# Cross-attention with a low-rank feed-forward on 8 cores: batches in pairs, 64-row logit products, centred rows of V

**Profiler page.** How to read it: one execution, slowest core, us unless ns; L and a number is a source line. 1 busy time by engine, 2 the same in 40 slices (tenths; PEclk the granted TensorE clock), 3 DMA queues, 4 the chain that set the end, 5 groups by cost and what they waited for, 6 DMA issues and landing times.

```text
span 97.6 us, 2072 instructions; the slowest of 8 cores (94.8 to 97.6 us)
## 1 busy us (share of the span) xinstructions
PE 84.2 (86%) x513; PEld 57.7 (59%) x513; DVE 80.3 (82%) x171; ACT 55.4 (57%) x115; POOL 49.2 (50%) x57
## 2 busy tenths in 40 slices
PE   2964299986889999998949999999999999979980
PEld 2831296755658465586333344788888587946870
DVE  2165576999999899999999999999899870399890
ACT  0070467997989989996489854504453634522300
POOL 4400255740588998963547257089365223736400
PEclk9999999999999999999999999999999999999999
DMA  0798999985100000009300000000000000000005
GB/s 19 208 175 245 331 304 328 218 244 171 44 0 0 3 0 0 0 0 295 141 3 0 0 0 0 3 7 0 0 0 0 0 0 7 3 0 0 0 25 197
DMA packets 3107, 7.25 MB, mean 74 GB/s; under 512 B 468, under 2 KB 980, under 8 KB 2840
## 3 DMA queue, kind: packets, MB, share of 16 engines
q1 hardware_dynamic: 3096, 7.12, 25.5%
HBM read 6.59 MB, written 0.52 MB: 73 GB/s over the span
## 4 chain that ended last, share of the span: by engine, by line
PE 56%; DVE 14%; issue 11%; DMA 8%; ACT 2%; SPq 2%; POOL 2%; DVEq 1%; ACTq 0%; POOLq 0%
PE ps_kl L644 11%; DMA vo_sb<-vo_w 8%; PE ps_m L526 7%; PE ps_q L551 6%; PE ps_qt L567 6%; PE ps_kt L512 4%; PE ps_q L661 3%; PE ps_kl L661 3%; DVE x_in L851 2%; PE ps_o L573 2%; DVE sum_q L901 2%; PE ps_m L573 2%; DVE neg_max_q L884 2%; PE ps_kl L502 2%; POOL x_stack L400 1%
## 5 line engine op out<-in xcount | busy, mean ns | idle before, releaser
L408 POOL TENSOR_TENSOR qn<-eq,rec_q 128x512 f32<-128x512 f32 x16 | 16.9, 1056 | 14.5 <-DVE rec_q L905 10.9
L742 ACT ACTIVATE ek<-ps_kl,neg_max_k 128x512 f32<-128x512 f32 x16 | 11.0, 686 | 1.8 <-DVE neg_max_k L867 1.6
L512 PE MATMUL ps_kt<-ident,ek 128*128 128x128 f32 x64 | 10.8, 295 | 1.2 <-ACT ek L742 1.1
L867 DVE TENSOR_REDUCE neg_max_k<-ps_kl 128x1 f32<-128x512 f32 x16 | 10.8, 675 | 0.9 <-PE ps_kl L502 0.8
L769 ACT ACTIVATE qT<-ps_qt 128x512 f32<-128x512 f32 x15 | 8.9, 597 | 3.8 <-PE ps_qt L567 3.8
L512 PEld LDWEIGHTS ps_kt<-ident,ek 128*128 128x128 f32 x64 | 8.0, 150 | 5.2 <-issue 4.1
L901 DVE TENSOR_REDUCE sum_q<-eq 128x8 f32<-128x512 f32 x16 | 10.6, 664 | 0.0
L567 PE MATMUL ps_qt<-ident,qn 128*128 128x128 f32 x64 | 9.8, 276 | 0.0
L750 ACT ACTIVATE ekT<-ps_kt 128x512 f32<-128x512 f32 x15 | 8.9, 596 | 1.5 <-PE ps_kt L512 1.3
L567 PEld LDWEIGHTS ps_qt<-ident,qn 128*128 128x128 f32 x64 | 7.5, 141 | 3.1 <-issue 2.2
L502 PE MATMUL ps_kl<-c_stack,WkT_hi 128*128 128x512 f32 x16 | 8.1, 509 | 1.2 <-ACT WkT_hi L724 0.8
(11 more groups left out here) (169 smaller groups left out, 198.7 us busy)
## 6 DMA issues: line engine op xcount, KB each, us to landing
vu_sb<-v_t SPq DMA_DIRECT2D x1, 1024.0 KB, 11.8
vu_sb<-u_t SPq DMA_DIRECT2D x1, 1024.0 KB, 5.7
c_in<-ctx_dup SPq DMA_DIRECT2D x3, 256.0 KB, 8.3
x_in<-x_dup SPq DMA_DIRECT2D x3, 256.0 KB, 8.5
q_first_sb<-q_first SPq DMA_DIRECT2D x2, 256.0 KB, 5.9
ctxT<-ctx_t SPq DMA_DIRECT2D x1, 512.0 KB, 9.3
x_pair<-x_nat SPq DMA_DIRECT2D x1, 512.0 KB, 10.3
r_sb<-r SPq DMA_DIRECT2D x1, 290.6 KB
```

Of the source, the lines that this page charges most:

```text
L408: pool.tensor_tensor(qn[v % 2][:], eq[v % 3][:], rec_q[:, v, :].unsqueeze(2).to_broadcast([P, HEADS, DH]), ALU.mult).then_inc(q_norm, 1)
L512: last = pe.transpose(ps_kt[:, j * P:(j + 1) * P], ek[k % 4][:, j * P:(j + 1) * P], ident[:])
L742: act.activation(ek[k % 4][:], ps_kl[k % 2][:], ACT.Exp, bias=neg_max_k[:, k:k + 1], accum_out=sum_k[:, b // 2, t, b % 2:b % 2 + 1]).then_ ...
L867: dve.tensor_reduce(neg_max_k[:, k:k + 1], ps_kl[k % 2][:], AX.X, ALU.max, negate=True).then_inc(k_max, 1)
```

**Old kernel.**

| | us |
|---|---|
| time, median of 3 (98.36 to 98.48) | 98.46 |
| span of the profiled execution, slowest core | 97.6 |
| spans of the eight cores | 94.8 to 97.6 |
| TensorE busy | 84.2 (86%) |
| VectorE busy | 80.3 (82%) |
| ScalarE busy | 55.4 (57%) |
| GpSimd busy | 49.2 (50%) |
| moved by DMA | 7.25 MB |

**Reference program.**

```python
# x, ctx: [32, 64, 512]; heads 8, dim_head 64
def xattn(q, k, v, Wq, Wk, Wv, Wo, bo, g):
    qh, kh, vh = (einsum("bcn,oc->bon", a, W).reshape(b, 8, 64, 512) for a, W in ((q, Wq), (k, Wk), (v, Wv)))
    qh = softmax(qh, axis=-2) * SCALE      # over the 64 channels of a head
    kh = softmax(kh, axis=-1)              # over the 512 positions
    out = einsum("bhde,bhdn->bhen", einsum("bhdn,bhen->bhde", kh, vh), qh).reshape(b, 512, 512)
    out = einsum("bcn,oc->bon", out, Wo) + bo
    return out / max(norm(out, axis=1), 1e-12) * g * 8
def ffn(x, ...):
    W = U_top * relu(S_top * alpha + beta) @ Vh_top + U_tail * S_tail @ Vh_tail \
        + (U_tail_r * S_tail_r) * relu(D) @ R @ Vh_tail_r
    return einsum("bsi,oi->bso", x, W) + bias
x = x + xattn(layernorm(x), ctx, ctx, ...)
return x + ffn(layernorm(x), ...)
```

**Change tried.** Key and query logits are formed for both batches of a pair at once: batch 0 in rows 0 to 63, batch 1 in rows 64 to 127, with three 64-row products for each (high by high, low by high, high by low) into two banks. c and x are loaded once, the layer norm of x is taken per pair. The rows of V (and of the rank-4 part) have their mean taken off before W is formed; the running sums of W, their product and the final correction go. There is a buffer of turned keys for each of the four batches (three before), U and V have a buffer each, x and Wq come through ScalarE's DMA queue, an exponential of one element stands first on ScalarE, eight query units (six before) have their maximum subtracted by a product, all copies of turned tiles are ScalarE's, and the warm-up products (nine, eight before) stand last in TensorE's order. All four orders are new.

```diff
-    warm_up0 k_logit0 k_logit1 vo_product0 k_turn0 k_logit2 k_logit3 k_turn1 k_logit4 k_turn2 q_logit0 q_logit1
...
+    k_logit0 q_logit0 k_turn0 q_shift0 k_logit1 q_shift1 k_turn1 q_logit1 k_turn2 k_logit2 q_shift2 q_shift3 k_turn3
...
+    ffn_half6 ffn_half7 warm_up0
...
-WARM_UPS = 8
-SHIFTED = 6
-K_COPY_VECTOR = [9]
-Q_COPY_VECTOR = [13]
+WARM_UPS = 9
+SHIFTED = 8
+K_COPY_VECTOR = []
+Q_COPY_VECTOR = []
 TAIL_PARTS = 4
 def key_unit(k):
-    return k // TILES, k % TILES
+    return 2 * (k // (2 * TILES)) + k % 2, k % (2 * TILES) // 2
 def query_unit(v):
-    if v < 2 * CHUNKS:
-        return v // CHUNKS, v % CHUNKS
-    return 2 + v % 2, (v - 2 * CHUNKS) // 2
+    return 2 * (v // (2 * CHUNKS)) + v % 2, v % (2 * CHUNKS) // 2
+def rows_of(b):
+    return slice(b % 2 * C, (b % 2 + 1) * C)
...
-            sp.dma_start(k_first_sb[:, 1, :], k_first[:, 1, :]).then_inc(c_landed[0], 16)
-            for i, at in enumerate(WK_PARTS):
-                sp.dma_start(k_first_sb[:, 0, at], k_first[:, 0, at]).then_inc(k_first_in[i], 16)
-            sp.dma_start(q_first_sb[:, 1, :], q_first[:, 1, :]).then_inc(x_landed[0], 16)
-            sp.dma_start(q_first_sb[:, 0, :], q_first[:, 0, :]).then_inc(q_first_in, 16)
+            sp.dma_start(wk_sb[:, WK_PARTS[0]], wk[:, WK_PARTS[0]]).then_inc(wk_in[0], 16)
+            sp.dma_start(c_in[:, 0, :], ctx[:, 0, :]).then_inc(c_landed[0], 16)
+            sp.dma_start(wk_sb[:, WK_PARTS[1]], wk[:, WK_PARTS[1]]).then_inc(wk_in[1], 16)
             sp.dma_start(vo_sb[:], vo_w).then_inc(vo_in, 16)
-            sp.dma_start(c_in[:, 0, :], ctx_dup[0]).then_inc(c_landed[1], 16)
-            sp.dma_start(x_in[:, 0, :], x_dup[0]).then_inc(x_landed[1], 16)
             sp.dma_start(ctxT[:], ctx_t).then_inc(ctxT_in, 16)
-            sp.dma_start(c_in[:, 1, :], ctx_dup[1]).then_inc(c_landed[2], 16)
-            sp.dma_start(vu_sb[:], v_t).then_inc(v_in, 16)
-            sp.dma_start(x_in[:, 1, :], x_dup[1]).then_inc(x_landed[2], 16)
+            sp.dma_start(c_in[:, 1, :], ctx[:, 1, :]).then_inc(c_landed[1], 16)
+            sp.dma_start(x_pair[:, 1, :], x_nat[:, 1, :]).then_inc(x_landed[1], 16)
             sp.dma_start(cols_sb[:], cols).then_inc(cols_in, 16)
-            sp.wait_ge(c_hi_ok[1], 1)
-            sp.wait_ge(c_ok, 1)
-            sp.dma_start(c_in[:, 0, :], ctx_dup[2]).then_inc(c_landed[3], 16)
+            sp.dma_start(v_sb[:], v_t).then_inc(v_in, 16)
             sp.dma_start(r4_sb[:], r4).then_inc(r4_in, 16)
+            sp.dma_start(u_sb[:], u_t).then_inc(u_in, 16)
             sp.dma_start(bias_bc[:], bias.to_broadcast([P, N])).then_inc(bc_in, 16)
...
+            def v_centre(r):
+                pool.wait_ge(v_mean_ok, r + 1)
+                pool.tensor_scalar(v_sb[:, r, :], v_sb[:, r, :], v_mean[:, r:r + 1], None, ALU.add).then_inc(v_cen_ok, 1)
+                last[0] = (v_cen_ok, r + 1)
...
-            def k_logit(k):
-                b, t = key_unit(k)
-                if k == 0:
-                    pe.wait_ge(c_first_ok, 2)
-                elif t == 0:
-                    pe.wait_ge(c_ok, b)
-                wait(pe, k_exp, k - 1)
-                for w in (WkT_hi, WkT_lo):
-                    if k < 2:
-                        pe.wait_ge(wk_hi_ok if w is WkT_hi else wk_lo_ok, k + 1)
-                    last = pe.matmul(ps_kl[k % 2][:], w[:, t * P:(t + 1) * P], c_stack[:, b, :], start=(w is WkT_hi),
-                                     stop=(w is WkT_lo))
-                last.then_inc(k_logits, 1)
+            def k_logit(u):
+                p, t = u // TILES, u % TILES
+                at = slice(t * P, (t + 1) * P)
+                wait(pe, k_exp, 2 * u)
+                for w, c in ((WkT_hi, c_hi), (WkT_lo, c_hi), (WkT_hi, c_lo)):
+                    if u < 2 and c is c_hi:
+                        pe.wait_ge(wk_hi_ok if w is WkT_hi else wk_lo_ok, u + 1)
+                    if t == 0 and w is WkT_hi:
+                        pe.wait_ge((c_hi_ok if c is c_hi else c_lo_ok)[p], 1)
+                    for b in range(2):
+                        last = pe.matmul(ps_kl[b][:], w[rows_of(b), at], c[rows_of(b), p, :],
+                                         start=(w is WkT_hi and c is c_hi), stop=(c is c_lo))
+                last.then_inc(k_logits, 2)
...
-            def q_logit(v):
-                b, j = query_unit(v)
-                if v == 0:
+            def q_logit(u):
+                p, j = u // CHUNKS, u % CHUNKS
+                at = slice(j * P, (j + 1) * P)
+                if u == 0:
                     pe.wait_ge(wq_lo_ok, 1)
                 if j == 0:
-                    pe.wait_ge(x_ok, b + 1)
-                if v >= 2:
-                    pe.wait_ge(*((q_exp, v - 1) if v - 2 < SHIFTED else (q_less, v - 1 - SHIFTED)))
-                for w in (WqT_hi, WqT_lo):
-                    last = pe.matmul(ps_q[v % 2][:], x_stack[:, b, j * P:(j + 1) * P], w[:], start=(w is WqT_hi),
-                                     stop=(w is WqT_lo))
-                last.then_inc(q_logits, 1)
+                    pe.wait_ge(x_lo_ok, p + 1)
+                if u:
+                    if 2 * u - 2 < SHIFTED:
+                        pe.wait_ge(q_exp, min(2 * u, SHIFTED))
+                    if 2 * u > SHIFTED:
+                        pe.wait_ge(q_less, 2 * u - SHIFTED)
+                for x, w in ((x_hi, WqT_hi), (x_lo, WqT_hi), (x_hi, WqT_lo)):
+                    for b in range(2):
+                        last = pe.matmul(ps_q[b][:], x[rows_of(b), p, at], w[rows_of(b), :],
+                                         start=(x is x_hi and w is WqT_hi), stop=(w is WqT_lo))
+                last.then_inc(q_logits, 2)
...
-            def w_rows(_):
-                pe.wait_ge(w_sum_split, 2)
-                pe.wait_ge(w_lo_ok, CHUNKS)
-                pe.wait_ge(ones_ok, 1)
-                for w in (W_sum_hi, W_sum_lo):
-                    last = pe.matmul(rows_bank[:], ones_r[:], w, start=(w is W_sum_hi), stop=(w is W_sum_lo))
-                last.then_inc(rows_mm, 1)
...
+            def x_high(p):
+                act.wait_ge(x_rs, p + 1)
+                act.wait_ge(cen_ok[p], 1)
+                act.activation(x_hi[:, p, :], x_cen[:, p, :], ACT.Identity, scale=rstd1[:, p:p + 1]).then_inc(x_hi_ok, 1)
...
+            def v_sum(r):
+                act.wait_ge(v_in, 16)
+                act.activation(x1b[r % 2][:], v_sb[:, r, :], ACT.Copy, scale=-1.0 / N,
+                               accum_out=v_mean[:, r:r + 1]).then_inc(v_mean_ok, 1)
             def v_high(r):
-                act.wait_ge(v_in, 16)
-                act.activation(V_hi[:, r, :], vu_sb[:, r, :], ACT.Copy).then_inc(v_hi_ok, 1)
+                act.wait_ge(v_cen_ok, r + 1)
+                act.activation(V_hi[:, r, :], v_sb[:, r, :], ACT.Copy).then_inc(v_hi_ok, 1)
...
+            act.dma_start(x_pair[:, 0, :], x_nat[:, 0, :]).then_inc(x_landed[0], 16)
+            act.dma_start(wq_sb[:], wq).then_inc(wq_in, 16)
+            act.wait_ge(warm_ok, 1)
+            act.activation(scratch[:], U_hi[:, 0, 0:1].bitcast(F32), ACT.Exp)
...
-            def x_normal(b):
-                dve.wait_ge(x_rs, b + 1)
-                dve.tensor_scalar(x_of(b), x_of(b), mv1[:, b, 0:1], rstd1[:, b:b + 1], ALU.subtract,
-                                  ALU.mult).then_inc(x_hat[b], 1)
+                dve.tensor_tensor(WqT_lo[:], wq_sb[:], WqT_hi[:], ALU.subtract).then_inc(wq_lo_ok, 1)
+            def x_stats(p):
+                dve.wait_ge(x_landed[p], 16)
+                dve.bn_stats(st1[:, p, :], x_pair[:, p, :]).then_inc(x_st, 1)
+            def x_moments(p):
+                dve.wait_ge(x_st, p + 1)
+                dve.bn_aggr(mv1[:, p, :], st1[:, p, :]).then_inc(x_mv, 1)
+            def x_variance(p):
+                dve.wait_ge(x_mv, p + 1)
+                dve.tensor_scalar(var1[:, p:p + 1], mv1[:, p, 1:2], LN_EPS, None, ALU.add).then_inc(x_var, 1)
+            def x_centre(p):
+                dve.wait_ge(x_mv, p + 1)
+                dve.tensor_scalar(x_cen[:, p, :], x_pair[:, p, :], mv1[:, p, 0:1], None, ALU.subtract).then_inc(cen_ok[p], 1)
+            def x_low(p):
+                dve.wait_ge(x_hi_ok, p + 1)
+                dve.scalar_tensor_tensor(out=x_lo[:, p, :], in0=x_cen[:, p, :], scalar=rstd1[:, p:p + 1], in1=x_hi[:, p, :],
+                                         op0=ALU.mult, op1=ALU.subtract).then_inc(x_lo_ok, 1)
...
-            def w_total(i):
-                dve.wait_ge(w_hi_ok[i], 1)
-                if i == 0:
-                    dve.tensor_copy(W_sum, w_bank[0][:]).then_inc(w_sum_ok, 1)
-                else:
-                    dve.wait_ge(w_sum_ok, i)
-                    dve.tensor_tensor(W_sum, w_bank[i % 2][:], W_sum, ALU.add).then_inc(w_sum_ok, 1)
-            def w_total_split(i):
-                if i == 0:
-                    dve.wait_ge(w_mm, CHUNKS)
-                    dve.wait_ge(w_sum_ok, CHUNKS)
```

(103 more changed lines are left out.)

218 lines of the change are left out of this document (67 added, 151 removed).

**Predicted.** TensorE and VectorE together were taken to bound the middle, with TensorE alone limiting afterwards. Sum: 98.46 - 3.7 (logit products) - 2 (start) - 0.5 (end) = 92.3 us, between 89.3 and 96.5.

**Outcome.** New time over old: 0.9725, so faster.

| | before | after |
|---|---|---|
| time, median of 4 (us) | 98.47 | 95.95 (95.08 to 97.16) |
| ratio | | 0.9725, 95% interval 0.9681 to 0.977 |
| span of the profiled execution, slowest core | 97.6 | 95.6 |
| spans of the eight cores | 94.8 to 97.6 | 93.0 to 95.6 |
| TensorE busy | 84.2 | 80.4, of it 2.2 the warm-ups behind the last product |

The kernel is faster, by 2.5 us where 6.2 were forecast. The profiled execution of after took 97.16 us, the highest of its four, so small differences of its absolute times are not used. Each ratio is taken over the executions in which neither half of the chip ran slower than the other, so it can differ a little from the quotient of the two medians.

What follows compares the result with a forecast made beforehand.

Steps and rivals of the forecast that it cites:

- TensorE, 3.7 us from 64 places to 48: Logit products on TensorE: two 64-row halves run side by side, 64 slots become 48, saving 16 x 0.23 = 3.7 us.
- The start, 2 us earlier: Kernel start: less to load, x and Wq on a second queue and vo_product later bring it 2 us earlier.
- The end, 0.5 us: End of the kernel: 0.5 us taken off in the sum.
- The warm-ups away from the start: TensorE's start: warm-up products leave it and go behind the last product; no size given.
- VectorE then no longer limits: VectorE's work: an estimated 10 to 14 us off its 80.3, so that TensorE limits instead.
- The other side: Strongest way to a slower kernel: serial halves plus waits, about 103 us; waits alone 98 to 99; slower 0.10.
- Halves one after the other: Logit products on TensorE, slower case: 64 slots become 96, 7.4 us more on the full engine.
- The waits for both exponentials: Logit banks, slower case: filled at once, freed only by both exponentials, they add waits; with waits alone 98 to 99 us.

**Why the forecast was right in the direction and wrong in the size.**

Forecast were 92.3 us from 98.46; the changed kernel takes 95.95, ratio 0.9725, so 2.5 us came of 6.2. The main cause of what was gained is that the two 64-row halves of a pair's logit products run side by side on TensorE. With the same products all put on rows 0 to 63, so that none can run beside another, the kernel took 118.97 us; the cores that had reached full rate by about 30 us ended 11 to 15 us later than in the change. Beside it the relief of VectorE counts: with 8.3 us of busy time put back on it as sums taken twice, the kernel took 105.06 us, and cores of undiminished clock ended 4.3 to 5.1 us later.

- **TensorE, 3.7 us from 64 places to 48.** The mechanism was right: six 64-row products start in three pairs 0.23 us apart. From the first turn of keys (the transpose of the first exponentials) to the last product the cores need 76.4 to 76.8 us where they needed 80.0 to 82.1, medians 4.5 us apart. That this is near 3.7 is in part luck. TensorE's busy time in the stretch fell by 2.0 us (medians 76.4 and 74.4), less than forecast, as it is at its lower rate for longer; its idle time fell by 2.3 us (4.6 and 2.3), for which the sum had no term. The longest of these waits, for the maxima of the queries from VectorE, went from 2.1 to 0.3 us on the slowest core. (The first turn is a fair boundary: ahead of it the new order makes the first query products, 1.3 us, and the old one made the vo product, 1.5 us.) The Trainium skill, TensorE: Matmul & The Clock Gate, Part 3 (packing small matmuls), states that products in different row groups run concurrently; the trace agrees.
- **The start, 2 us earlier. This is the step that failed.** It was argued from "less to load, x and Wq on a second queue, and the vo product later". TensorE no longer stands for the vo weights, 3.2 us before on the slowest core, but its first key product begins 4.2 us later (medians 6.4 and 10.6). The first unit needs as much as before: the context, Wk, x and Wq, 256 KB each. Before, the context was sent first and landed at 3.7 to 4.4 us; now it is sent behind a part of Wk and beside x and Wq on the second queue, and lands at 7.2 to 9.6. With x and Wq sent behind the keys on one queue it landed at 5.8 to 7.2. ScalarE's list puts Wq and x ahead of it besides, so the first key product begins at 9.6 to 12.0 us instead of 6.2 to 7.0, and the first turn at 14.1 instead of 11.9 (medians of the cores). That is 2.2 us later where 2 us earlier was forecast, a miss of 4.2 us, more than the whole difference of 3.65 us between forecast and time.
- **The end, 0.5 us.** It did not come: from the start of the last product to the end it is 3.1 to 3.2 us in both kernels. The sum by the traces is -4.5 + 2.2 = -2.3 us, and the median span of the cores fell from 96.4 to 94.1.
- **What of the start could be had.** With the context rounded first on ScalarE, and no transfer moved, the first turn came at 13.0 and the median span was 92.7 us; the time, 95.61 us, is not clearly different. With x and Wq sent behind the keys the first turn came at 11.0 to 13.0, but the first query product 2.2 us later on the slowest core, and the kernel took 98.25 us: an earlier key product alone is worth nothing.
- **The warm-ups away from the start, which the forecast named but put no price on.** After, TensorE has done nothing before its first product, and its products are 0.43 us apart until about 18 to 22 us on seven of eight cores (before until about 14 to 20). With 24 warm-ups that reach up to the first product they are 0.23 us apart at once, and five of eight cores ended at 91.3 to 92.3 us. So this stretch is worth about 2 us. But three cores then had their clock lowered after a wait and ended at 94.3 to 96.2, and the kernel took 97.23 us. With nine at the start, as before, 96.78 us: they end at 6 us, and the products behind the idle time are 0.43 us apart all the same. The Trainium skill, TensorE: Matmul & The Clock Gate, Part 1 (the HAM clock gate), says that the default state is throttled and activity releases it. The rows of the 24 warm-ups agree, 0.43 us a product before and 0.23 after. The run with all products on rows 0 to 63 fits less well, as TensorE was busy there without a gap and still at the lower rate until about 30 us on five cores and 44 us on three.
- **"VectorE then no longer limits."** This was wrong too. Its busy time fell by 14.9 us, a little more than the 10 to 14 forecast, but unevenly: from 60 to 75 us it went from 14.76 to 10.46, from 30 to 60 us only from 29.07 to 27.96. In the middle three engines are full, as ScalarE went there from 23.98 to 28.05, and 8.3 us of busy time added to VectorE cost 4.3 to 5.1 us even where the clock held. The Trainium skill, TensorEngine Tiling (Array Packing), under PSUM Bottleneck, says that tiling speeds TensorE and not the evacuation; this agrees with VectorE's 93% from 30 to 60 us.
- **The other side.** Halves one after the other and 103 us did not come; forced, it would have been far worse than that (118.97 us), as the price of slow products at the start was missing from it. The waits for both exponentials did not come either: behind the first turn TensorE waits 0.6 us at most for exponentials of the keys, 1.5 to 2.2 before.

Open: how the 4.5 us divide between the cause of fewer places and that of VectorE's relief, since both were only made worse and not undone one by one, and idle time can shrink by either; and why issuing all products of one batch before those of the other took 97.8 us, when its trace shows the same three places for six behind the first unit and a start only 0.9 us longer.

**What to carry to other kernels.**

Halves of the contraction rows that belong to different units can share TensorE's time, and where TensorE is full this comes off the end. Price the start apart from the body: list the bytes that the first unit needs and the order in which the first engine takes them, and read when both inputs of the join are there, not when the first product begins. Where the time is that of the slowest core, a wait that one core meets when its work comes 2 us earlier can cost more than those 2 us.

**What the runs showed of the hardware.**

- The halves run side by side even if the program issues three products of one half and then three of the other: the first and the fourth start within about 0.02 us, 0.3 us ahead of the second. The Trainium skill, TensorE: Matmul & The Clock Gate, Part 3, says that products start and end strictly in program order; by the names of the trace this run differs, and the measurement decides here.
- TensorE's clock was granted at 0.50 (1.2 GHz) around waits in the middle of a busy kernel: with 24 warm-ups, behind 2.53 us of waiting on one core, until about 33 us, and behind 1.71 us on another; with the sums taken twice, around a wait of 2.32 us that ended at 64.0 to 65.6 us on six cores; with x and Wq sent behind the keys, behind about 1 us of waiting at 60 us on four cores. The wait alone does not decide it: with the sums taken twice core 6 stood the same 2.32 us and its products stayed 0.23 us apart, and so did those of four cores in the last case.
- A mean clock of 1.000 is no proof of full rate: it is printed for the changed kernel, whose first products start 0.43 us apart. The distance between starts of equal products is the better reading.
- With every logit product on the same 64 rows, TensorE stayed at the lower rate until about 30 us on five cores and until about 44 us on three, though from the first turn on it had no idle time.
